# Counting repeated edges with fp32 keys and one accumulating comparison per tile, and a new order of the carry rows' products

### Which function is being tuned?

```python
messages = jnp.einsum('ei,oi->eo', x[col], W) + b
out = jax.ops.segment_sum(messages * agg_weight, row, num_segments=x.shape[0])
...
x = _layernorm(x + _L0_gnn_ref(x, edge_index, L0_gnn_W, L0_gnn_b, L0_gnn_agg_weight), axis=-1)
```

### What does the change do?

Keys become exact fp32 numbers: the rank of the target within its tile, times 8192, plus the source. They are made by rows of tiles in the setup, and TensorE turns them for the per-partition form. A batch has 16 tiles instead of 8. The three passes over a batch (xor, comparison times weight, reduction) become one comparison per tile that also accumulates its row sums. The carry windows but the last are placed among the others, and each waits for the batches of its own tiles only. Arrays that fall away or share memory, and a correction of the rows of padding edges, are left out here.

```diff
@@ -38,7 +38,9 @@
 CARRY = -(-TILES // P)
 ALL_WINDOWS = WINDOWS + CARRY
 TABLE_ROWS = NODES_PAD + 2 * P
-PAIR_BATCH = 8
+PAIR_BATCH = 16
+BATCH_SHIFT = 4
+assert 1 << BATCH_SHIFT == PAIR_BATCH
 PAIR_BATCHES = -(-TILES // PAIR_BATCH)
 PAIR_TILES = PAIR_BATCH * PAIR_BATCHES
 BLOCK = P * WINDOWS * P
@@ -180,7 +181,11 @@
         step_i = sb("step_i", [P, STEP_COLUMNS], I32)
         tile_dst = sb("tile_dst", [P, TILE_ROWS, P], I32)
         tile_src = sb("tile_src", [P, TILE_ROWS, P], I32)
-        tile_key = sb("tile_key", [P, TILE_ROWS, P], I32)
+        tile_key = sb("tile_key", [P, TILE_ROWS, P])
+        changed = sb("changed", [P, TILE_ROWS, P])
+        inside = sb("inside", [P, TILE_ROWS, P])
+        key_ps = [ctx.enter_context(nc.psum_tensor(f"key_ps{h}", [P, 4, P], F32)) for h in range(2)]
+        keys_turned, key_kept = sems(nc, ctx, "keys_turned", "key_kept")
         v_in = sb("v_in", [P, WINDOWS])
         tile_no = sb("tile_no", [P, TILE_ROWS])
         lowest = sb("lowest", [P, TILE_ROWS])
@@ -258,6 +263,13 @@
                     act.dma_start(block_window(mem, w), zeros[:].rearrange("p (k r) -> p k r", r=P)
                                   ).then_inc(mem.zeroed, 16)
 
+            @block.tensor
+            def _(pe):
+                pe.wait_ge(keys_made, 1)
+                for c in range(TILE_ROWS):
+                    last = nc.tensor.transpose(key_ps[c // 4][:, c % 4, :], tile_key[:, c, :], mem.ident[:])
+                last.then_inc(keys_turned, 1)
+
             @block.gpsimd
             def _(pool):
                 pool.memset(zeros[:], 0.0)
@@ -292,6 +304,23 @@
                 nc.vector.tensor_scalar(mem.ident[:], mem.column[:], mem.lane[:], None, ALU.is_equal)
 
                 dve.wait_ge(tiles_in, 32)
+                nc.vector.memset(changed[:, :, 0:1], 0.0)
+                nc.vector.memset(inside[:, :, 0:1], 0.0)
+                nc.vector.memset(inside[:, :, 1:P], 1.0)
+                link_op(nc.vector.tensor_tensor(changed[:, :, 1:P], tile_dst[:, :, 1:P], tile_dst[:, :, 0:P - 1],
+                                                ALU.not_equal))
+
+                link_op(nc.vector.tensor_tensor_scan(tile_key[:].rearrange("p c e -> p (c e)"),
+                                                     inside[:].rearrange("p c e -> p (c e)"),
+                                                     changed[:].rearrange("p c e -> p (c e)"), 0.0, ALU.mult, ALU.add))
+                link_op(nc.vector.tensor_scalar(tile_key[:], tile_key[:], float(1 << KEY_BITS), None, ALU.mult))
+                dve.wait_ge(sources_in, 32)
+                whole = PAIR_TILES // P
+                nc.vector.tensor_tensor(tile_key[:, 0:whole, :], tile_key[:, 0:whole, :], tile_src[:, 0:whole, :],
+                                        ALU.add)
+                rest = slice(0, PAIR_TILES - whole * P)
+                nc.vector.tensor_tensor(tile_key[rest, whole, :], tile_key[rest, whole, :], tile_src[rest, whole, :],
+                                        ALU.add).then_inc(keys_made, 1)
                 nc.vector.tensor_reduce(lowest[:], tile_dst[:], AX.X, ALU.min)
                 link_op(nc.vector.tensor_reduce(highest[:], tile_dst[:], AX.X, ALU.max))
 
@@ -316,19 +345,13 @@
                                         ALU.max).then_inc(edges_ready, 1)
                 nc.vector.tensor_copy(mem.v[:], v_in[:])
 
+                dve.wait_ge(keys_turned, 1)
+                nc.vector.tensor_copy(mem.key[:, 0:4 * P], key_ps[0][:].rearrange("p c t -> p (c t)"))
+                nc.vector.tensor_copy(mem.key[:, 4 * P:PAIR_TILES],
+                                      key_ps[1][:].rearrange("p c t -> p (c t)")[:, 0:PAIR_TILES - 4 * P])
+
                 dve.wait_ge(indices_in, 32)
-                nc.vector.tensor_copy(mem.src_f[:], mem.src_i[:])
                 nc.vector.tensor_copy(mem.dst_f[:], dst_i[:])
-                link_op(nc.vector.tensor_scalar(mem.key[:], dst_i[:, 0:PAIR_TILES], KEY_BITS, None, ALU.logical_shift_left))
-                nc.vector.tensor_tensor(mem.key[:], mem.key[:], mem.src_i[:, 0:PAIR_TILES], ALU.bitwise_or)
-                link_op(nc.vector.tensor_scalar(tile_key[:], tile_dst[:], KEY_BITS, None, ALU.logical_shift_left))
-                dve.wait_ge(sources_in, 32)
-                whole = PAIR_TILES // P
-                nc.vector.tensor_tensor(tile_key[:, 0:whole, :], tile_key[:, 0:whole, :], tile_src[:, 0:whole, :],
-                                        ALU.bitwise_or)
-                rest = slice(0, PAIR_TILES - whole * P)
-                nc.vector.tensor_tensor(tile_key[rest, whole, :], tile_key[rest, whole, :], tile_src[rest, whole, :],
-                                        ALU.bitwise_or).then_inc(keys_made, 1)
                 dve.wait_ge(all_reduced, 1)
                 last1, far_first = over_all[:, 0:WINDOWS], over_all[:, WINDOWS:2 * WINDOWS]
                 v_top = over_all[:, 2 * WINDOWS:2 * WINDOWS + 2]
@@ -589,16 +613,16 @@
 
         ident = sb("ident", [P, P], BF16)
         first_seen = sb("first_seen", [P, P])
-        keys = sb("keys", [P, 2, PAIR_BATCH, P], I32)
-        same = sb("same", [P, 2, PAIR_BATCH, P])
+        keys = sb("keys", [P, 2, PAIR_BATCH, P])
+        same = sb("same", [P, PAIR_BATCH, P], BF16)
         count = sb("count", [P, PAIR_TILES])
         value = sb("value", [P, PAIR_TILES], BF16)
         place = sb("place", [P, PAIR_TILES], I32)
         spare = sb("spare", [P, PAIR_TILES], I32)
         before = sb("before", [P, PAIR_TILES], I32)
         row_f = sb("row_f", [P, PAIR_TILES])
-        part_f = sb("part_f", [P, PAIR_TILES])
         part_i = sb("part_i", [P, PAIR_TILES], I32)
+        part_f = part_i[:].bitcast(F32)
         later = sb("later", [P, 2, PAIR_BATCH], I32)
         blocks = sb("blocks", [P, 2, WINDOWS, P], BF16)
         turned = sb("turned", [P, 2, WINDOWS, P], BF16)
@@ -611,7 +635,13 @@
         keys_in = sems(nc, ctx, *(f"b0_keys_in{k}" for k in range(2)))
         placed = sems(nc, ctx, *(f"b0_placed{k}" for k in range(4)))
         blocks_in = sems(nc, ctx, *(f"b0_blocks_in{k}" for k in range(2)))
-        order = list(range(ALL_WINDOWS))
+        order = []
+        for w in range(WINDOWS):
+            order.append(w)
+            order += [WINDOWS + c for c in range(CARRY - 1) if TILES * (w + 1) // WINDOWS // P == c + 1
+                      and TILES * w // WINDOWS // P == c]
+        order.append(ALL_WINDOWS - 1)
+        assert sorted(order) == list(range(ALL_WINDOWS))
         flat = mem.blocks.rearrange("n (r o) -> (n r) o", o=1)
         with nc.Block() as block:
             @block.sync
@@ -664,13 +696,12 @@
                 for b in range(PAIR_BATCHES):
                     dve.wait_ge(keys_in[b % 2], 16 * (b // 2 + 1))
                     c = slice(PAIR_BATCH * b, PAIR_BATCH * b + PAIR_BATCH)
-                    shape = [P, PAIR_BATCH, P]
-                    linked(nc.vector.tensor_tensor(keys[:, b % 2], keys[:, b % 2],
-                                                   mem.key[:, c].unsqueeze(2).broadcast_to(shape), ALU.bitwise_xor))
-                    linked(nc.vector.scalar_tensor_tensor(same[:, b % 2], keys[:, b % 2], 0.0,
-                                                          first_seen[:].unsqueeze(1).broadcast_to(shape),
-                                                          ALU.is_equal, ALU.mult))
-                    linked(nc.vector.tensor_reduce(count[:, c], same[:, b % 2], AX.X, ALU.add))
+                    for i in range(PAIR_BATCH):
+                        t = c.start + i
+                        last = nc.vector.scalar_tensor_tensor(same[:, i, :], keys[:, b % 2, i, :], mem.key[:, t:t + 1],
+                                                              first_seen[:], ALU.is_equal, ALU.mult,
+                                                              accum_out=count[:, t:t + 1])
+                    linked(last)
                     nc.vector.tensor_copy(value[:, c], count[:, c])
                     linked(nc.vector.tensor_scalar(later[:, b % 2, :], count[:, c], LATER - 0.5, -1.0,
                                                    ALU.is_gt, ALU.mult))
@@ -715,7 +746,7 @@
                     if w < WINDOWS:
                         act.wait_ge(built, act.value_load(mem.last_batch[0:1, w:w + 1], min_val=1, max_val=PAIR_BATCHES))
                     else:
-                        act.wait_ge(built, PAIR_BATCHES)
+                        act.wait_ge(built, min(PAIR_BATCHES, P * (w - WINDOWS + 1) // PAIR_BATCH))
                     if j >= 2:
                         act.wait_ge(turned_made, TURNS * (j - 1))
                     act.dma_start(blocks[:, j % 2], block_window(mem, w)).then_inc(blocks_in[j % 2], 16)
```

More of the change, by code:

```diff
@@ L78, in __init__ @@
         self.src_i = sb("src_i", [P, TILES_PAD], I32)
-        self.src_f = sb("src_f", [P, TILES_PAD])
         self.dst_f = sb("dst_f", [P, TILES_PAD])
@@ L110, in __init__ @@
```

(13 more changed lines are left out.)

### Where does the old version spend its time?

How to read it: one execution, slowest core, us unless ns; L and a number is a source line. 1 busy time by engine, 2 the same in 40 slices (tenths; PEclk the granted TensorE clock), 3 DMA queues, 4 the chain that set the end, 5 groups by cost and what they waited for, 6 DMA issues and landing times. The chain is left out here.

```text
span 4808.2 us, 88266 instructions
## 1 busy us (share of the span) xinstructions
PE 3407.8 (71%) x30194; PEld 2893.5 (60%) x30195; DVE 2569.1 (53%) x5513; ACT 1648.5 (34%) x3736; POOL 1795.2 (37%) x1756
## 2 busy tenths in 40 slices
PE   0011004888878259999999647983699999999995
PEld 0011003877867248888888546873377777777774
DVE  3078997656655570000000160115588888888888
ACT  0001001344434154000000020003288888888885
POOL 1037777777760000000000000000266666666663
PEclk9955557999999679999999878996899999999998
DMA  9944333333323323333333227981244444444444
GB/s 350 430 162 164 122 120 101 125 116 120 125 84 125 87 85 92 129 113 112 112 112 119 88 69 242 318 266 28 92 134 134 135 133 134 135 134 133 135 135 100
DMA packets 359293, 679.60 MB, mean 141 GB/s; under 512 B 68901, under 2 KB 270927, under 8 KB 344319
## 3 DMA queue, kind: packets, MB, share of 16 engines
q1 hardware_dynamic: 260190, 323.01, 21.8%
q10 hardware_dynamic: 27394, 234.37, 12.7%
q0 software_dynamic: 71456, 118.57, 9.4%
HBM read 536.86 MB, written 138.88 MB: 141 GB/s over the span
## 5 line engine op out<-in xcount | busy, mean ns | idle before, releaser
L908 PE MATMUL s1n_sums_ps<-weigh_pieces,s1n_blocks 128*128 128x258 bf16 x8550 | 972.9, 276 | 138.7 <-DVEq L1494 129.9
L1282 POOL DMA_INDIRECT s_rows<-b_rows,step_src x888 | 893.0, 1006 | 410.1 <-issue 236.8
L908 PEld LDWEIGHTS s1n_sums_ps<-weigh_pieces,s1n_blocks 128*128 128x128 bf16 x8550 | 839.2, 98 | 272.2 <-DVEq L1494 132.3
L699 POOL DMA_INDIRECT blocks<-b_value,b_place x831 | 849.5, 1022 | 271.2 <-issue 250.9
L759 PE MATMUL b_sums_ps<-m_pieces,b_turned 128*128 128x128 bf16 x8550 | 491.3, 220 | 364.6 <-DVE x_one L688 364.6
L759 PEld LDWEIGHTS b_sums_ps<-m_pieces,b_turned 128*128 128x128 bf16 x8550 | 484.3, 98 | 364.7 <-issue 364.7
L732 ACT ACTIVATE b_turned<-b_turned_ps 128x1024 bf16<-128x1024 bf16 x399 | 336.4, 954 | 982.5 <-PE b_turned_ps L746 781.7
L688 DVE TENSOR_TENSOR x_one<-x_one,b_sums_ps 128x512 f32<-128x512 f32 (+1 forms) x741 | 478.0, 668 | 330.9 <-PE b_sums_ps L759 330.8
L431 ACT ACTIVATE xt<-p_turned 128x128 f32<-128x128 f32 (+2 forms) x200 | 71.2, 357 | 1393.3 <-PE p_turned L406 1391.4
L1397 PE MATMUL s_z_ps<-l_nodes,l_acc 128*128 x1776 | 500.9, 405 | 38.0
L1382 PE MATMUL s_z_ps<-w,s_edge 128*128 128x256 f32 x1776 | 468.8, 387 | 73.7 <-issue 41.4
(11 more groups left out here) (217 smaller groups left out, 4053.1 us busy)
## 6 DMA issues: line engine op xcount, KB each, us to landing
blocks<-zeros ACTq DMA_DIRECT2D x57, 1600.0 KB, 38.9
b_blocks<-blocks ACTq DMA_DIRECT2D x57, 1600.0 KB
s1n_blocks<-blocks SPq DMA_DIRECT2D x114, 800.0 KB, 6.0
s_edge<-edge_attr SPq DMA_DIRECT2D x888, 64.0 KB, 2.2
b_keys<-key_rows SPq DMA_DIRECT2D x104, 512.0 KB, 3.8
s_blocks<-blocks SPq DMA_DIRECT2D x57, 800.0 KB, 6.3
s_blocks<-blocks ACTq DMA_DIRECT2D x57, 800.0 KB, 8.2
s_rows<-b_rows,step_src POOLq DMA_INDIRECT x888, 2.9
```

Source lines behind the costliest of these rows:

```text
L699: pool.indirect_dma_start(flat, bass.IndirectOffsetOnAxis(ap=place[:, t:t + 1], axis=0), value[:, t:t + 1], None).then_inc(placed[b % 4], 16)
L908: last = nc.tensor.matmul(sums_ps[j % SUM_SLOTS][:], blocks[:, j % BLOCK_SLOTS, k, :], pieces[:, k, e, :], start=(k == 0 and e == 0), stop ...
L1282: pool.indirect_dma_start(rows[:, u, :], None, mem.b_rows, bass.IndirectOffsetOnAxis(ap=mem.step_src[:, STEPS * g + u:STEPS * g + u + 1], ...
```

### What were the times without the change?

| what | value |
|---|---|
| median of three runs | 4822.44 us (4819.18 to 4822.81) |
| the profiled execution's span | 4808.2 us |
| TensorE matmul busy | 3407.8 us (71%) |
| VectorE busy | 2569.1 us (53%) |
| GpSimd busy | 1795.2 us (37%) |
| ScalarE busy | 1648.5 us (34%) |

### What happened to the run time?

Run time went down by 2.2%.

The changed kernel takes 4718.06 us (4715.52 to 4721.63), the kernel before 4820.81 us beside it: ratio 0.9784, 95% interval 0.977 to 0.9798, 102.75 us less. The forecast was 4728 us.

A forecast was written before the change was run, and what follows sets the result against it. In the block stage GpSimd's scatters never wait long and TensorE idles until about 790 us, leaving twelve windows behind the last scatter. Tail 82 us and scatters 14 us, about 95 us saved, gave 4728 us, between 4685 and 4775.

The forecast's parts named there:

- Counting: Block stage, VectorE: one 128x128 comparison a tile at 351 ns, 832 make 292 us, with small operations about 320 us.
- the forecast 650: Block stage: TensorE can start near 650 us instead of 790, and now follows GpSimd.
- The tail: Block stage, behind the last scatter: six windows left instead of twelve, 85 us instead of 167, 82 us saved.
- The scatters: Block stage, GpSimd: counting for some 130 us less gives back about 0.15 us on 90 scatters, 14 us.
- The danger named: Block stage: two-input comparisons hold GpSimd off, 3 us a scatter for 320 us, kernel about 4870 us; chance of slower 0.07.

### Why the prediction held, and which terms were off

**The main cause.** The gain lies in the stage that counts edges and scatters the counts: it ended at 1493.8 us instead of 1593.4. Neither part of the change brings it alone. With the short counting but the carry windows still last, the kernel took 4776.49 us (ratio 0.9937 to the kernel before); with the new order but the old counting, 4794.29 us (0.9966); with both, 0.9784. The larger batch adds nothing on balance: the changed kernel with batches of 8 tiles came to 0.9771 (0.9755 to 0.9788), which overlaps the 0.977 to 0.9798 of the changed one. The old counting kept VectorE busy until 783 us, and TensorE, which needs VectorE to take its sums, then had 57 windows of 13.95 us to do, 795 us, whatever their order, and one wait of 14.8 us near the end. The short counting lets TensorE catch up with GpSimd's scatters; only then do the windows that may be done before the last scatter count. Of the six carry windows that are moved, five thereby leave the tail, the work behind the last scatter, which shrinks from 168 us to 100.

**Counting.** The prediction took 351 ns for a comparison of 128x128 and about 320 us in all; the comparison itself takes 345 ns, but one starts every 0.27 us, and counting ran 325 to 612 us, 287 us. TensorE started at 613 us instead of the forecast 650. That difference was probably worth nothing: with batches of 8 tiles TensorE started at 690 us and the stage ended at 1485 us, no later, though there the smaller batches were also released sooner.

**The tail.** The prediction counted twelve windows behind the last scatter of the kernel before; its trace has eleven and the wait of 14.8 us. It left six, 85 us, for the changed kernel and so saved 82 us. There were seven windows and a break that cost some 7 us, 100 us where the kernel before had 164, so the term brought 64. The mis-sized step is the number of windows left. ScalarE's load of a window's block, freed at 1378 us, needed the first 800 tiles, and the scatter of the last of them had started 25 us earlier (31 scatters of 1.26 us ahead of the last one at 1392.5 us), since a batch of 16 (20 us) is released for reading only when the batch after next has been issued. With the release one batch earlier six windows are left, the tail is 81 us and the kernel's ratio 0.9747.

**The scatters.** The prediction gave GpSimd 14 us back, by 0.15 us on each of 90 scatters that no longer meet the counting. The last scatter came 36 us earlier: the scatters' busy time fell by 40 us, from 849.5 to 809.4, and the first one started 4 us later. The mis-sized step is the surplus while VectorE counts (the time by which scatters come further apart than undisturbed), taken as unchanged: it fell from 0.15 to 0.06 us a scatter (85 and then 91 scatters in 120 us, against 95 to 96 undisturbed). A scatter that starts while a VectorE instruction with two inputs in SBUF runs is held, so the length of one instruction matters: between 480 and 600 us the longest scatter took 1.08 us beside instructions of 128 columns, 1.51 us beside 1024 columns (the kernel before) and 2.48 us beside 2048 columns, where a scatter came every 1.88 us. Three passes in place of the single comparison, all else as changed, ended the scatters 120 us later and took 4827.99 us, 0.4% more than the kernel before beside it. With the second input in PSUM every scatter in the same stretch took 954 to 962 ns, and the kernel's ratio fell to 0.975. The Trainium skill, page "SBUF — State Buffer", section "Who interferes with whom", says that a VectorE instruction with two SBUF inputs contends with a GpSimd instruction that reads SBUF. The traces agree: a scatter took 1054 ns in the middle beside comparisons with both inputs in SBUF and 958 with one of them in PSUM.

**The sum.** The forecast of 82 and 14 us, about 95, came out as 64 and 36, 100 in the trace: one term 18 us too large and one 22 us too small. That the total came so near is luck.

**The danger named.** The prediction feared that short comparisons with two inputs, back to back, would hold GpSimd off, at 3 us a scatter, a price that no run shows. The opposite holds here: beside the short comparisons no scatter in that stretch took more than 1.08 us, while passes of 2048 columns held scatters for up to 2.48 us.

### What carries over to other kernels?

Two changes that each look small may be worth much only together: ask, for each engine's chain, whether it is held by its start or by what it follows, and change the order only where it follows. Where GpSimd issues indirect DMAs beside VectorE, look at the length of VectorE's instructions with two SBUF inputs: here both shorter ones and one input in PSUM helped. A release in steps of a batch leaves the consumer behind at the end of the stage, here by one window of seven and 19 us for one batch of 16 tiles; release as early as the data allows.

### What was not expected of the hardware?

The surplus of a scatter grows faster than the length of the passes beside it: 0.06, 0.15 and 0.6 us with passes of 128, 1024 and 2048 columns, with a share of two-input time that is about the same in the last two. The timelines show why: a held scatter ends some 0.83 us behind the pass in which it started, and the next one starts 0.30 us later. GpSimd, then VectorE, in the kernel before:

```profile
520.61 1.49 POOL L699 DMA_INDIRECT blocks<-b_value,b_place  x1 [0.30 <-issue]
522.41 0.96 POOL L699 DMA_INDIRECT blocks<-b_value,b_place  x1 [0.30 <-issue]
...
520.06 1.22 DVE L668 TENSOR_TENSOR b_keys<-b_keys,key 128x1024 int32<-128x1024 int32 x1
521.31 1.23 DVE L670 SCALAR_TENSOR_TENSOR b_same<-b_keys,b_first_seen 128x1024 f32<-128x1024 int32 x1
```

The scatter at 520.61 us meets the first two-input pass and pays 0.54 us; the next one starts 0.13 us before the second such pass ends and goes free. Between 480 and 600 us 28 of 84 scatters were held. With passes of 2048 columns the next scatter meets the second pass with over 1 us to run and is held again (2.47 us at 517.58 us, then 2.02 us at 520.36 us): 32 of 64 were held, and each for longer.

GpSimd's queue runs ahead of its engine. The release that stands behind the last scatter in the program freed a load at 1378.36 us, when the last scatter itself started only at 1392.48 us, 14.1 us later: twelve scatters were issued and still to be started. The load freed at 1359.43 us, whose release stands behind the scatter that started at 1373.55 us, gives the same 14.1 us. This is inferred from the order of the program and the times.

In all traces with the new kernel's order or counting TensorE breaks off near the end of the stage for 2.7 to 6.5 us, with no cause but "issue"; in the changed kernel it is 4.8 us, with VectorE idle over the same time. In each of the seven the break begins 9 to 13 us after the last scatter has started. Its cause stays open.
